# A new order of spreads, side work and convolution taps in a scan block, and attention's first chunk of probabilities between the second chunk's maxima

### Which function is being tuned?

```python
# mamba: xz = rmsnorm(x) @ in_proj.T; x_ssm, z = split(xz)
x_ssm = silu(causal_conv_4_taps(x_ssm) + conv_b)          # per channel, d_inner = 256
Bp, Cp, dt_raw = x_ssm @ x_proj.T                          # 16 states
delta = softplus(dt_raw @ dt_w.T + dt_b)
h_t = exp(delta * A) * h_(t-1) + delta * B_t * x_t         # for each channel and state
y_t = sum_n(h_t * C_t) + x * D_skip
out = x + (y * silu(z)) @ out_proj.T
# attention, 4 heads of 32, 2 key/value heads, causal
attn = softmax(mask(q @ k.T * scale)); out = (attn @ v) @ o_w.T
```

### Which lines change?

In the front, the second half of chunk 0 gets a plain projection on TensorE and the four taps on VectorE; the second half of chunk 1 is convolved during the first pair of the scan. In the scan, spreads of B use two banks from the tenth VectorE pair on, side work moves by a pair or two, and the last pair's product with C is made by VectorE straight from the row in PSUM. In attention, scores and maxima come in halves of two heads with a pair of banks each, and the transposed scores, exponentials and value products of chunk 0 stand between the maxima of chunk 1, with two banks for chunk 0's transposed scores.

```diff
+                def convolve():
+                    for j in (3, 2, 1, 0):
+                        back = DCONV - 1 - j
+                        raw = bank(IN_BANK[1], 0, CT - back)
+                        if back == 0:
+                            dve.wait_ge(S["inproj_ready"], count("inproj_ready", 1))
+                            nc.vector.tensor_scalar(vx_sb, raw, W("taps", j, j + 1), W("cb"), ALU.mult,
+                                                    ALU.add).then_inc(S["tap_ready"], 1)
+                        else:
+                            dve.wait_ge(S["tap_ready"], count("tap_ready", back))
+                            nc.vector.scalar_tensor_tensor(out=vx_sb[:, back:CT], in0=raw, scalar=W("taps", j, j + 1),
+                                                           in1=vx_sb[:, back:CT], op0=ALU.mult,
+                                                           op1=ALU.add).then_inc(S["tap_ready"], 1)
...
+                def last_product(h):
+                    i = 2 * NPAIR - 2 + h
+                    dve.wait_ge(S["row_ready"], count("row_ready", c_row(NPAIR - 1) + 1))
+                    dve.wait_ge(S["hc_summed"], count("hc_summed", i + 1 - NHC))
+                    dve.wait_ge(S["state_ready"], count("state_ready", i + 1))
+                    nc.vector.tensor_tensor(hc_sb[:, i % NHC, :], state_sb[:, i % NST, :], bank(ROW_BANK_S),
+                                            ALU.mult).then_inc(S["lasthc_ready"], 1)
...
+        def b_bank(j):
+            return 0 if j < B_ALONE else j % 2
...
                 pe.wait_ge(setup_pool, 1)
+                pe.wait_ge(S["xn_ready"], count("xn_ready", 1))
+                mm(bank(IN_BANK[1]), win_sb[:, 128:256], xn_sb[:, DCONV - 1:DCONV - 1 + CT], start=True,
+                   stop=True).then_inc(S["inproj_ready"], 1)
                 conv_bias(0)
-                conv_bias(1)
                 conv(0)
-                conv(1)
...
                 conv_bias(2)
                 conv(2)
-                conv_bias(3)
-                conv(3)
...
+                    if k == 0:
+                        conv_bias(3)
+                        conv(3)
...
-                    nc.vector.tensor_reduce(to, banks(k, HEADS)[:, :, 0:k1 - k0], AX.X, ALU.max,
+                    nc.vector.tensor_reduce(to, banks(4 + 2 * a, 2)[:, :, 0:k1 - k0], AX.X, ALU.max,
...
-                    for h in range(HEADS):
+                    for h in (2 * a, 2 * a + 1):
                         rows = slice(32 * h, 32 * h + 32)
-                        last = mm(bank(k + h, 0, k1 - k0), q_sb[rows, i * 128:(i + 1) * 128], k_sb[rows, k0:k1],
+                        last = mm(bank(4 + h, 0, k1 - k0), q_sb[rows, i * 128:(i + 1) * 128], k_sb[rows, k0:k1],
...
-                for w in range(6, 12):
-                    scores(w)
-                scores_t(0)
+                scores(10)
+                scores(11)
+                scores_t(0, (0, 1))
+                scores(12)
+                scores_t(0, (2, 3))
+                scores(13)
+                scores_t(1, (0, 1))
+                scores(14)
+                weighted(0)
+                scores(15)
+                scores_t(1, (2, 3))
+                scores(16)
+                scores_t(2, (0, 1))
+                scores(17)
+                weighted(1)
+                scores(18)
+                scores_t(2, (2, 3))
+                scores(19)
+                scores(20)
+                scores_t(3, (0, 1))
+                scores(21)
+                weighted(2)
+                scores(22)
+                scores(23)
+                scores_t(3, (2, 3))
+                weighted(3)
                 max_rows(1)
-                scores_t(1)
-                weighted(0)
-                scores_t(2)
-                weighted(1)
-                scores_t(3)
-                weighted(2)
-                scores_t(4)
-                weighted(3)
+                scores_t(4, range(HEADS))
```

More of the change, by code:

```diff
@@ L26 @@
 EPS_RMS, EPS_LN = 1e-6, 1e-5
-W_COLS = {"in": 512, "xp": 2 * 33, "nm": 1, "na": 1, "nf": 1, "dtw": 2, "dtb": 2, "dsk": 2,
+W_COLS = {"in": 512, "xp": 2 * 33, "nm": 1, "na": 1, "nf": 1, "cb": 1, "taps": DCONV, "dtw": 2, "dtb": 2, "dsk": 2,
           "b1": 4, "alog": 32, "out": 256, "q": 128, "k": 64, "v": 64, "o": 128, "gate": FFN,
@@ L183, in bank @@
             return ps[rows, k * CT + a:k * CT + b]
-        B_BANK, ROW_BANK_S, Y_BANK, DECAY_BANK = 0, 2, 4, 6
+        ROW_BANK_S, Y_BANK, DECAY_BANK = 2, 4, 6
+        B_ALONE = 10
         XBC_BANK, XDT_BANK = [4, 3], [5, 1]
-        IN_BANK = [0, 1, 1, 3, 1, 3, 1, 3]
-        MAMBA_BANK = [1, 3]
-        Q_BANK, K_BANK = [1, 0], [3, 1]
+        IN_BANK = [0, 1, 1, 3, 3, 3, 3, 3]
+        MAMBA_BANK = [3, 3]
+        Q_BANK, K_BANK = [3, 0], [3, 1]
         def banks(k, n, rows=slice(0, 128)):
@@ L211, in build @@
         OPROJ_BANK = [7, 6]
+        PV_BANK, DEN_BANK = [2, 6], [3, 7]
         ROW_BANK = [0, 5]
@@ L339, in pool_drive @@
                                             ALU.mult).then_inc(S["pooldrive_ready"], 1)
-                for k in range(NPAIR):
+                for k in range(NPAIR - 1):
                     if k in (8, 10, 11, 12):
@@ L392, in _, with tanh_taps @@
                 act.wait_ge(setup_dve, N_SETUP_DVE)
+                def tanh_taps():
+                    act.wait_ge(S["tap_ready"], count("tap_ready", DCONV))
+                    nc.scalar.activation(thx_sb[:, 0, 1, :], vx_sb, ACT.Tanh, scale=0.5).then_inc(S["tanh_ready"], 1)
                 def tanh_x(u):
@@ L481, in _ @@
                                              ).then_inc(S["decay_ready"], 1)
-                    store_c_row(k)
+                    if k < NPAIR - 1:
+                        store_c_row(k)
                     if k + 3 in POOL_PAIRS:
@@ L492, in _ @@
                         tanh_x(2)
+                    if k == 2:
                         tanh_x(3)
@@ L558, in inverse_sum @@
                         act.wait_ge(S["den_ready"], count("den_ready", 1))
-                    nc.scalar.activation(log_sb[:, c, :], bank(7), ACT.Ln).then_inc(S["logden_ready"], 1)
+                    nc.scalar.activation(log_sb[:, c, :], bank(DEN_BANK[c]), ACT.Ln).then_inc(S["logden_ready"], 1)
                     act.wait_ge(S["logden_ready"], count("logden_ready", c + 1))
@@ L692, in _ @@
                 nc.vector.tensor_scalar(nega_sb[:, :], a_sb[:, :], -1.0, None, ALU.mult).then_inc(S["nega_ready"], 1)
+                convolve()
                 gate_x(0)
-                gate_x(1)
+                dve.wait_ge(S["tanh_ready"], count("tanh_ready", 2))
+                nc.vector.scalar_tensor_tensor(out=xs_sb[:, 0, 1, :], in0=thx_sb[:, 0, 1, :], scalar=1.0, in1=vx_sb,
+                                               op0=ALU.add, op1=ALU.mult).then_inc(S["gated_ready"], 1)
                 dt0()
@@ L726, in drive @@
                     nc.vector.tensor_tensor(drive_sb[:, slot:slot + 2, :], du_sb[:, k // NSTATE, :, :],
-                                            twice(bank(B_BANK)), ALU.mult).then_inc(S["drive_ready"], 1)
+                                            twice(bank(b_bank(j))), ALU.mult).then_inc(S["drive_ready"], 1)
                 def finish_y(c, h):
@@ L765, in _ @@
                                                      ALU.mult, ALU.add).then_inc(S["state_ready"], 1)
-                    if k == 1:
-                        gate_x(2)
-                        gate_x(3)
+                        if k == NPAIR - 1:
+                            last_product(h)
+                    if k in (1, 2):
+                        gate_x(k + 1)
                     if k == 6:
@@ L774, in _ @@
                         bc_parts(1)
[L775 to L778, removed]
+                    if k in (10, 12, 14, 16):
+                        gate_z(4 + (k - 10) // 2)
                     if k == 18:
@@ L794, in store_k1, with head_max @@
                 def store_k1():
-                    dve.wait_ge(S["qk_ready"], count("qk_ready", 2))
+                    dve.wait_ge(S["k_ready"], count("k_ready", 2))
                     nc.vector.tensor_copy(k_sb[:, CT:SEQ], bank(K_BANK[1])).then_inc(S["k_stored"], 1)
[L798 to L803, removed]
-                    nc.vector.tensor_reduce(to, banks(k, HEADS)[:, :, 0:k1 - k0], AX.X, ALU.max,
+                def head_max(x):
+                    w, a = x // 2, x % 2
+                    i, k0, k1 = near_unit(w)
+                    dve.wait_ge(S["scores_ready"], count("scores_ready", x + 1))
+                    at = HEADS * i + 2 * a
+                    to = farmax_sb[:, at - 16:at - 14] if w >= 4 and k0 == 0 else negmax_sb[:, at:at + 2]
+                    nc.vector.tensor_reduce(to, banks(4 + 2 * a, 2)[:, :, 0:k1 - k0], AX.X, ALU.max,
                                             negate=True).then_inc(S["headmax_ready"], 1)
@@ L825, in _ @@
                 add_mamba(1)
-                head_max(0)
-                head_max(1)
```

(129 more changed lines are left out.)

48 lines of the change are left out of this document (23 added, 25 removed).

### What did one profiled run look like?

One profiled execution on the slowest core, in us unless ns is written; L12 is line 12 of the kernel. 1 busy time (PEld: TensorE's weight loads), 2 busy tenths in 40 slices (PEclk: granted clock), 3 DMA queues, 4 the chain that ended last, 5 costly groups with the idle time before them and its releaser, 6 DMA issues. The chain is left out here.

```text
span 564.3 us, 6428 instructions
## 1 busy us (share of the span) xinstructions
PE 453.3 (80%) x1804; PEld 186.6 (33%) x1804; DVE 370.9 (66%) x395; ACT 295.7 (52%) x521; POOL 231.5 (41%) x121
## 2 busy tenths in 40 slices
PE   4985877787888689989989497778878767998885
PEld 1322322233334233333643132222323243333335
DVE  3179699889956722855225769989998466066514
ACT  4146686756722025764824649775665101476482
POOL 4406599998960000000000449999899000000010
PEclk9995998989999859999979789898999976799998
DMA  6000000000000000001010000000000000000011
GB/s 230 0 0 2 1 1 0 1 1 0 0 3 0 1 0 1 2 1 37 1 42 0 0 2 0 0 1 2 0 0 2 0 1 0 1 1 2 0 37 39
DMA packets 1768, 5.82 MB, mean 10 GB/s; under 512 B 320, under 2 KB 320, under 8 KB 1600
## 3 DMA queue, kind: packets, MB, share of 16 engines
q1 hardware_dynamic: 1728, 5.34, 2.6%
HBM read 4.29 MB, written 1.05 MB: 9 GB/s over the span
## 5 line engine op out<-in xcount | busy, mean ns | idle before, releaser
L351 POOL TENSOR_TENSOR hc_sb<-state_sb,crow_sb 128x1024 f32<-128x1024 f32 x64 | 151.2, 2378 | 96.6 <-DVE state_sb L764 90.3
L1020 PE MATMUL ps<-hc_sb,c_sb 128*128 128x512 f32 x256 | 127.9, 623 | 6.5 <-POOL hc_sb L351 6.3
L479 ACT ACTIVATE ps<-delta_sb,nega_sb 128x512 f32<-128x512 f32 x128 | 86.3, 690 | 42.7 <-DVE state_sb L764 35.2
L986 PE MATMUL ps<-bc_sb,selbc_sb 96*128 96x512 bf16 x128 | 47.1, 407 | 52.6 <-ACT crow_sb L441 21.3
L356 POOL TENSOR_TENSOR delta_sb<-delta_sb,b_sb 128x512 f32<-128x512 f32 x4 | 4.2, 1039 | 207.2 <-DVE delta_sb L899 207.2
L551 ACT ACTIVATE state_sb<-ps 128x512 f32<-128x512 f32 (+3 forms) x96 | 39.3, 496 | 56.6 <-PE ps L1160 52.9
L726 DVE TENSOR_TENSOR drive_sb<-du_sb,ps 128x1024 f32<-128x1024 f32 x44 | 53.6, 1217 | 17.7 <-PE ps L986 15.0
L1020 PEld LDWEIGHTS ps<-hc_sb,c_sb 128*128 128x128 f32 x256 | 47.6, 196 | 52.1 <-issue 36.1
L764 DVE TENSOR_TENSOR_SCAN state_sb<-ps,drive_sb 128x512 f32<-128x512 f32 x48 | 55.5, 1203 | 3.1 <-ACT ps L479 3.1
L764 DVE TENSOR_TENSOR_SCAN state_sb<-ps,carry_sb,drive_sb 128x512 f32<-128x512 f32 x40 | 48.6, 1263 | 0.0
L986 PEld LDWEIGHTS ps<-bc_sb,selbc_sb 96*128 96x128 bf16 x128 | 12.5, 98 | 108.9 <-ACT crow_sb L441 45.4
(11 more groups left out here) (159 smaller groups left out, 652.4 us busy)
## 6 DMA issues: line engine op xcount, KB each, us to landing
x_sb<-x SPq DMA_DIRECT2D x3, 512.0 KB, 3.5
w_sb<-wts SPq DMA_DIRECT2D x1, 1365.0 KB, 9.2
out<-out_sb SPq DMA_DIRECT2D x4, 256.0 KB, 2.1
state_sb<-convw SPq DMA_DIRECT2D x1, 640.0 KB, 7.0
c_sb<-cst SPq DMA_DIRECT2D x1, 337.0 KB, 5.3
w_sb<-wts SPq DMA_DIRECT2D x1, 311.5 KB, 5.6
b_sb<-b SPq DMA_DIRECT2D x1, 0.5 KB, 6.7
```

The lines of the kernel that those rows point to most:

```text
L351: nc.gpsimd.tensor_tensor(hc_sb[:, slot:slot + 2, :], state_sb[:, st:st + 2, :], twice(crow_sb[:, k % NCROW, :]), ALU.mult).then_inc(S["hc ...
L479: nc.scalar.activation(decay(2 * k + h), delta_sb[:, c, h, :], ACT.Exp, scale=nega_sb[:, NSTATE * h + n:NSTATE * h + n + 1]).then_inc(S["d ...
L986: return mm(to, selbc_sb[0:96, n, :], bc_sb[0:96, c, :], start=True, stop=True)
L1020: mm(bank(Y_BANK + h), C("ident"), hc_sb[:, (2 * k + h) % NHC, :], start=False, stop=(k % NSTATE == NSTATE - 1)).then_inc(S["hc_summed"], 1)
```

### How fast was the old version?

| | |
|---|---|
| median of 3 runs | 563.88 us (563.05 to 566.01) |
| the profiled execution: own time, span | 566.2 us, 564.3 us |
| mean granted TensorE clock | 0.918 |
| busy: TensorE | 453.3 us (80%) |
| busy: VectorE | 370.9 us (66%) |
| busy: ScalarE | 295.7 us (52%) |
| busy: GpSimd | 231.5 us (41%) |

### What was expected?

The prediction took GpSimd and VectorE to hold the scan and waits between engines to be what can shorten; savings of about 15.5 us per batch, 31 us in all, gave 533 us, range 520 to 546.

### Did it help?

The edit cost 2.2% of the run time.

The changed kernel takes 578.02 us (median of 4 runs, 573.35 to 579.71) against 564.72 us before; the ratio is 1.0221, with a 95% interval of 1.0188 to 1.0254. It was forecast to fall to 533 us and it rose. An execution more than 1.5% above the fastest of its kernel counts as slow and does not enter a ratio.

A forecast was written before the change was run, and what follows sets the result against it.

The forecast's parts named there:

- putting chunk 0's steps between chunk 1's maxima: Attention: TensorE's work grows to about 29 us, chunk 1's exponentials start near 212 us; 7 us saved per batch (4 to 11).
- such a half takes nearly as long as all four heads: Attention scores: each half was expected to take nearly the 1.14 us of four heads, so TensorE's work grows.
- The strongest way to the other side: Attention: halves cost as much as wholes and wait in TensorE's fixed order, outweighing other savings; about 568 us, slower 0.04.
- 2.8 us for the second gate: Front: with taps on VectorE, the second gate follows the first within a tanh; about 2.8 us saved per batch.
- 1.7 us for the first spread: Front: VectorE's wait behind chunk 1's convolution goes, as half of that moves into the scan; 1.7 us saved per batch.
- the 2 us forecast: Scan's end: VectorE waits 3.79 us for GpSimd's last product and sums; two products on VectorE leave about 2 us saved.
- The 1.5 us for a second bank of spreads: Scan: a second bank removes short waits, but GpSimd is full there; 1.5 us saved per batch.
- The finer maxima of chunk 0: Attention: maxima of chunk 0 in finer pieces give 0.5 us per batch.

### Why was the prediction wrong?

**The main cause.** The change made TensorE the engine that sets attention's pace, and TensorE was then granted half its clock for a part of that stretch in batch 0 and most of it in batch 1. From chunk 0's last maxima to chunk 1's first sum of probabilities, the changed kernel took 41.5 us in batch 0 at a mean granted clock of 0.84 and 54.6 us in batch 1 at 0.57, with the same instructions; before, it took 40.3 us at 0.75 and 40.5 us at 0.70. With 28 full-width matmuls per batch added to the changed kernel, whose results are thrown away, the clock was 1.00 in both batches and the stretch took 41.4 us in each. The kernel fell from 578.0 to 567.4 us (ratio to before 1.0221 and 1.0021) in spite of about 14.8 us of added work (an estimate: 28 pairs in two batches at 0.53 us).

**The step that failed.** The prediction said that putting chunk 0's steps between chunk 1's maxima would bring TensorE's work to about 29 us and save 7 us per batch. Up to chunk 1's last maxima TensorE was busy for 34.43 us in batch 0 and 45.74 us in batch 1. At the full clock the sum would have been about right: taking the added matmuls out of the run at the full clock leaves about 28.8 us (36.24 less 14 pairs at 0.53), and about 34.0 us for the whole stretch against 40.3 before. Both are estimates, and no run had the full clock without added work. What failed is the tacit step that the stretch would run at that clock. The trace of before already had the warning: the mean clock of the stretch that was to be rearranged was 0.75 and 0.70, and four heads of scores took 2.09 us in it:

```profile
195.80 2.09 PE L1115 MATMUL ps<-delta_sb,l_sb 32*128 32x512 f32 x8 [0.52 <-DVE negmax_sb L804]
```

The sum took 1.14 us for them, from a row at the full clock. Before, TensorE was busy for 31.41 of the stretch's 40.27 us, so that waits hid a part of the low clock; the plan made the stretch TensorE's own, and nearly all of what the clock cost was passed on.

**The halves.** The change makes scores for two heads at a time instead of four. That such a half takes nearly as long as all four heads was predicted and held: 1.13 us for four instructions on two row groups against 1.14 us for eight on four, both at the full clock. The whole score group took 53.1 us busy instead of 27.6, but only 41.7 us in the run whose two stretches had the full clock, so the clock is a large part of that growth too. The Trainium skill, "TensorEngine Tiling (Array Packing)", section "Theoretical Speedup", gives a tiling factor of four, and up to four times the speed, where a dimension is 32 or less. The trace shows four heads in the time of two; no run here has one head alone. The halves alone are enough for the loss: with halves but chunk 0's steps behind all maxima the kernel took 580.1 us, at a clock of 0.64 in both stretches, against 562.6 us with the attention of before and the same front and scan. Whole units do not surely avoid it. With the two halves issued next to each other the score group fell to 29.3 us, and the kernel took from 563.95 us at a mean clock of 0.913 to 582.13 us at 0.890; the stretches of the longest execution took 46.3 and 46.6 us at 0.63, with waits for the maxima besides.

**The waits.** The strongest way to the other side was said to be that halves cost as much as wholes and wait in turn, with 568 us. The first part held. The waits didn't come: TensorE was busy for 45.74 of 47.49 us in batch 1 up to chunk 1's last maxima.

**Front and scan.** The front's terms (2.8 us for the second gate, 1.7 us for the first spread) were nearly right: the first drive began 4.83 us earlier in batch 0. In batch 1 the front became 6.9 us shorter (22.53 to 15.65), but there the clock had a part: it was 0.91 before and 1.00 after, and the same instructions took 20.55 us at 0.83 in the run with 28 added matmuls. At the scan's end the wait fell by 2.3 us, but the two products that VectorE took over cost it 1.4 us, and from the last pair's first scan to the gate only 0.6 us of the 2 us forecast was left. The 1.5 us for a second bank of spreads did not show: the scan from its first drive to the gate of y took 129.23 us instead of 126.63 in batch 0 and 128.32 instead of 126.17 in batch 1. VectorE's waits in it moved to other places, and no run separates the second bank from the side work that moved. Of 16 us forecast for front and scan in two batches, the profiled execution kept 7.0, and the kernel with the old attention was 3.7 us faster than before (562.6 against 566.3 us). The finer maxima of chunk 0 gave nothing (15.53 us instead of 15.07).

**What stays open.** Why the chip granted half the clock to this stretch is not settled. It did so with halves, in the profiled execution with whole units between chunk 0's steps, and with 14 added matmuls per batch (583.3 us); 28 of them kept it full. What interleaving whole units gains or costs at a full clock was not measured either.

### What carries over to other kernels?

Before summing durations for a rearranged stretch, read its granted clock beside its busy time: a busy TensorE is not a fast one, and halves of scores of the same shape took 1.13 us at the full clock and 2.08 us at half. Here two heads of 32 rows took as long as four, so splitting four to get a finer pipeline nearly doubled their price. Where two repetitions of the same instructions differ in length, compare their clocks before looking for a wait.

### What did the runs show of the hardware?

- The clock stayed at half while TensorE was busy. In batch 1 of the changed kernel it fell in a stretch in which TensorE was busy for 3.26 of 4.00 us, and it was 0.50 in the next one, in which the profile counts 4.00 of 4.00 us (lines below). The engine did matmuls of 32 rows, two heads at a time, value products and masks. The Trainium skill, "TensorE: Matmul & The Clock Gate", section "What's actually happening", says that the half rate is the default and that activity releases it. The traces agree on the two levels (2.08 us and 1.13 us for halves of scores of the same shape), and show that time counted as busy doesn't tell which of them is granted.

```profile
448.20:452.20 4.00, 3.34 (x30) 2.33 (x28) 2.75 (x5) 1.19 (x2) 0.00 (x0) 1.00 0.00 0
452.20:456.20 4.00, 3.26 (x16) 1.50 (x18) 2.15 (x4) 0.00 (x0) 0.00 (x0) 0.72 0.00 0
456.20:460.20 4.00, 4.00 (x14) 1.28 (x12) 0.85 (x1) 1.09 (x2) 0.00 (x0) 0.50 0.00 0
```

- Added work made a kernel faster: 28 overwritten matmuls of 128 rows per batch, 578.0 to 567.4 us, and the spread of the runs fell from 6.4 us to 0.6 us.
- The same kernel varies with its clock: the one with the two halves next to each other took 563.95 us at a mean clock of 0.913 and 582.13 us at 0.890.
- The clock also changes stretches whose instructions are the same: the front of batch 1, up to the scan's first drive, took 15.65 us at 1.00 in the changed kernel and 20.55 us at 0.83 in the one with 28 added matmuls.
